# Attention stage: low halves, retrieval sum and constant row on VectorE, rounding on ScalarE, the sum by an accumulating DMA

**Trace summary.** How to read it: one execution, slowest core, us unless ns; L and a number is a source line. 1 busy time by engine, 2 the same in 40 slices (tenths; PEclk the granted TensorE clock), 3 DMA queues, 4 the chain that set the end, 5 groups by cost and what they waited for, 6 DMA issues and landing times. The chain is left out here.

```text
span 1358.0 us, 18831 instructions
## 1 busy us (share of the span) xinstructions
PE 955.6 (70%) x4926; PEld 781.9 (58%) x4926; DVE 1154.3 (85%) x2347; ACT 723.7 (53%) x1723; POOL 1029.4 (76%) x877
## 2 busy tenths in 40 slices
PE   5796868778686868678786620088777777777775
PEld 4575656566565656566565510076666666666664
DVE  3879999999999999999999899967667676676664
ACT  3676666666565666666575410045454454454443
POOL 3799989898998989899998610057777777777776
PEclk8888888878788888888788765589999999999998
DMA  5122132212212221221222150035555454554554
GB/s 153 32 67 84 41 99 82 73 65 84 89 40 98 82 98 40 97 83 42 89 83 76 64 170 0 0 77 87 87 86 88 83 90 84 86 88 83 89 89 61
DMA packets 85890, 105.53 MB, mean 78 GB/s; under 512 B 8777, under 2 KB 78946, under 8 KB 85858
## 3 DMA queue, kind: packets, MB, share of 16 engines
q0 software_dynamic: 26624, 39.86, 17.3%
q1 hardware_dynamic: 59234, 65.30, 14.7%
HBM read 47.47 MB, written 57.67 MB: 77 GB/s over the span
## 5 line engine op out<-in xcount | busy, mean ns | idle before, releaser
L380 PE MATMUL bank<-xn_split,w_split 128*128 128x512 f32 x1152 | 355.5, 469 | 168.3 <-POOL xn_split L870 154.8
L380 PEld LDWEIGHTS bank<-xn_split,w_split 128*128 128x128 f32 x1152 | 258.3, 231 | 240.9 <-issue 130.8
L945 POOL DMA_INDIRECT out_x<-trig,ids_out x128 | 204.0, 1594 | 63.9 <-DVE trig L843 37.4
L930 POOL DMA_INDIRECT trig<-xn_rows,ids_in x128 | 128.1, 1000 | 58.5 <-issue 29.4
L437 PE MATMUL bank<-xn_split,w_split 128*128 (+1 forms) x768 | 169.2, 356 | 0.2 <-ACT retr_sq L563 0.2
L510 ACT ACTIVATE row_area<-x_sb,shift,rstd 128x256 f32<-128x256 f32 x128 | 70.0, 594 | 177.3 <-POOL shift L884 177.3
L410 PE MATMUL bank<-wo_c,retr 128*128 128x257 f32 x512 | 143.6, 404 | 10.8 <-ACT proj L541 10.8
L691 DVE TENSOR_TENSOR_SCAN w_nat<-restart,bound 128x1024 f32<-128x1024 f32 x64 | 146.7, 2292 | 1.2
L893 POOL TENSOR_TENSOR base_sb<-x_sb,row_area 128x512 f32<-128x512 f32 x64 | 142.4, 2224 | 0.0
L569 ACT ACTIVATE w_split<-bank 128x256 fp32r<-128x256 f32 x128 | 49.0, 383 | 161.4 <-PE bank L460 161.4
L437 PEld LDWEIGHTS bank<-xn_split,w_split 128*128 128x128 f32 x768 | 130.5, 191 | 0.7 <-ACT retr_sq L563 0.6
(11 more groups left out here) (126 smaller groups left out, 2432.5 us busy)
## 6 DMA issues: line engine op xcount, KB each, us to landing
xn_rows<-row_area SPq DMA_DIRECT2D x16, 1408.0 KB, 6.6
x_sb<-in_L_attn_x SPq DMA_DIRECT2D x64, 256.0 KB, 2.8
out_x<-base_sb SPq DMA_DIRECT2D x32, 512.0 KB, 3.5
row_area<-in_L_ffn_Wqkv SPq DMA_DIRECT2D x8, 384.0 KB, 8.3
trig<-xn_rows,ids_in POOLq DMA_INDIRECT x128, 3.0
out_x<-trig,ids_out POOLq DMA_INDIRECT x128, 3.8
logit_rows<-lg_sb SPq DMA_DIRECT2D x64, 16.0 KB
frac<-logit_rows SPq DMA_DIRECT2D x2, 512.0 KB, 3.9
```

Of the source, the lines that this page charges most:

```text
L380: mm = pe.matmul(bank[:, :], w_split[:, n, c, wp, f * P:(f + 1) * P], part[:, j, c, :], start=(g + c == 0), stop=(g + c == 3))
L930: nc.gpsimd.indirect_dma_start(out=xg[:, g, :], out_offset=None, in_=xn_rows, in_offset=bass.IndirectOffsetOnAxis(ap=ids_in[:, m:m + 1].bi ...
L945: nc.gpsimd.indirect_dma_start(out=out_rows, out_offset=bass.IndirectOffsetOnAxis(ap=ids_out[:, m:m + 1].bitcast(U32), axis=0), in_=xp[:, ...
```

**Old kernel.**

| what | before |
|---|---|
| median of 3 runs | 1360.63 us (1359.7 to 1360.92) |
| span of the profiled execution | 1358.0 us |
| busy: TensorE, VectorE, ScalarE, GpSimd | 955.6, 1154.3, 723.7, 1029.4 us |
| busy from 920 us to the end: TensorE, VectorE, ScalarE, GpSimd | 332.3, 295.3, 211.4, 323.7 of 438 us |
| VectorE busy, 800 to 860 us (top-k) | 58.4 of 60 us |
| longest waits, 200 to 680 us | ScalarE L510 for GpSimd L884 121.5 us; TensorE L380 for GpSimd L870 114.0 us; ScalarE L533 for GpSimd L903 47.7 us |

**Computes.**

```python
xn = layernorm(x)                                   # no gain, no bias
key, value, query = xn @ Wk.T + bk, xn @ Wv.T + bv, xn @ Wq.T + bq
key_phase   = tanh(key   @ Wkp.T + bkp) * phase_scale
query_phase = tanh(query @ Wqp.T + bqp) * phase_scale
mem_real = cumsum(value * cos(key_phase))           # within chunks of 64 tokens
mem_imag = cumsum(value * sin(key_phase))
retrieved = (mem_real * cos(query_phase) + mem_imag * sin(query_phase)) / 16
attn = xn + layernorm(retrieved, ln_g, ln_b) @ Wo.T + bo
out  = x + attn + experts(xn)    # top-k tokens of each expert, small attention, scatter-add
```

**Change tried.**

- GpSimd no longer makes the low halves, the retrieval sum, `shift`, x plus xn and the constant row. It scales each tile of `x` in place to x(1 + rstd) + shift, two tiles per unit, still takes the powers, and issues one accumulating DMA per half.
- VectorE takes the low half straight from PSUM (`rest_of_pair`), the retrieval sum, `shift`, `rstd_plus`, and adds the constant row in the operation that scales the projected row. It writes that to `attn_sb`. It no longer rounds.
- ScalarE rounds the phase (`whole`) and no longer copies the transposed pair to `xn_stage`.
- The scaled x is stored to the output by SyncE, two tiles at a time, and `attn_sb` is added to it in memory by the accumulating DMA. The next tiles of x are loaded after that store has landed.
- `turned` has one buffer in place of two, and the order of operations within a step changes on ScalarE, VectorE and GpSimd.

```diff
...
-                if has(s, 2, UNITS - 6):
-                    xb = 2 * k + (m - 2) // 4
-                    sp.wait_ge(base1_done, 8 * k + m - 1)
-                    load_x(xb + 2, ((m - 2) // 4) % 2, (m - 2) % 4)
-                if m % 2 == 0 and has(s, 8, UNITS + 7):
-                    h_b, j = 2 * k + (m - 8) // 4, ((m - 8) // 2) % 2
-                    sp.wait_ge(final_done, 4 * (4 * k + (m - 8) // 2) + 4)
-                    sp.dma_start(out_tiles[h_b][:, TPH * j:TPH * j + TPH, :],
-                                 base_sb[:, ((m - 8) // 4) % 2, TPH * j:TPH * j + TPH, :]).then_inc(out_out[j], 16)
+                if has(s, 0, UNITS):
+                    sp.wait_ge(base_done, 2 * u + 2)
+                    settle(sp, sp_passed)
+                    sp.dma_start(out_tiles[b][:, 2 * (m % 4):2 * (m % 4) + 2], x_sb[:, slot, 2 * (m % 4):2 * (m % 4) + 2]
+                                 ).then_inc(base_out[m % 2], 16)
+                if has(s, 1, UNITS + 1):
+                    mq = (m - 1) % 8
+                    sp.wait_ge(base_out[mq % 2], 16 * (4 * k + (m - 1) // 2) + 16)
+                    settle(sp, sp_passed)
+                    if has(s, 1, UNITS - 7):
+                        load_x(2 * k + (m - 1) // 4 + 2, mq // 4, mq % 4)
...
                     wait(pe, xn_done, 2 * q + 10)
-                    wait(pe, hi_done, q + 4)
+                    wait(pe, lo_done, q + 4)
...
-                if has(s, -3, PAIRS + 1):
-                    qslot = (mq // 4 + 1) % 2
-                    if mq % 4 == 0:
-                        wait(act, xn_out[qslot], 16 * (k + ((m - 1) // 4 + 1) // 2))
-                    wait(act, base1_done, u - 4)
-                    wait(act, shift_done, q + 5)
-                    for t in range(2):
-                        nc.scalar.activation(xn_sb[:, qslot, 2 * (mq % 4) + t, 0:D],
-                                             x_sb[:, qslot, 2 * (mq % 4) + t, :], ACT.Identity,
-                                             bias=shift[:, mq % 2, t:t + 1], scale=rstd[:, mq % 2, t:t + 1]
-                                             ).then_inc(xn_done, 1)
-                if has(s, 0, UNITS):
-                    wait(act, frac_done, u - 1)
-                    for n, (bank, ready) in enumerate(((ps[0], k_mm), (ps[1], q_mm))):
-                        act.wait_ge(ready, u + 1)
-                        nc.scalar.activation(tanhs[:, m % 2, n, :], bank[:, :], ACT.Tanh,
-                                             bias=kq_bias[:, n, f:f + 1]).then_inc(tanh_done, 1)
...
                                          bias=halfpi[:, 0:1]).then_inc(trig_done, 1)
+                if has(s, 0, UNITS):
+                    for n, (bank, ready) in enumerate(((ps[0], k_mm), (ps[1], q_mm))):
+                        act.wait_ge(ready, u + 1)
+                        nc.scalar.activation(tanhs[:, m % 2, n, :], bank[:, :], ACT.Tanh,
+                                             bias=kq_bias[:, n, f:f + 1]).then_inc(tanh_done, 1)
+                    if s is not None and s < 1:
+                        act.wait_ge(fold_done, 4)
+                    act.wait_ge(tanh_done, 2 * u + 2)
+                    nc.scalar.activation(whole[:, :], tanhs[:, m % 2].rearrange("p n t -> p (n t)"), ACT.Identity,
+                                         bias=round_col[:, 0:1], scale=turns[:, f:f + 1]).then_inc(whole_done, 1)
...
+                if has(s, -3, PAIRS + 1):
+                    qslot = (mq // 4 + 1) % 2
+                    if mq % 4 == 0:
+                        wait(act, xn_out[qslot], 16 * (k + ((m - 1) // 4 + 1) // 2))
+                    wait(act, shift_done, q + 5)
+                    for t in range(2):
+                        nc.scalar.activation(xn_sb[:, qslot, 2 * (mq % 4) + t, 0:D],
+                                             x_sb[:, qslot, 2 * (mq % 4) + t, :], ACT.Identity,
+                                             bias=shift[:, (mq + 4) % 8, t:t + 1], scale=rstd[:, mq % 2, t:t + 1]
+                                             ).then_inc(xn_done, 1)
...
                     wait(act, tp_mm, q + 5)
-                    wait(act, lo_done, q + 3)
-                    both = ps[4][:, :].rearrange("p (c d) -> p c d", c=2)
-                    nc.scalar.activation(xn_stage[:, mq % 2], both, ACT.Copy).then_inc(stage_done, 1)
-
-                    nc.scalar.activation(xn_hi[:, mq // 2 % 2, :, mq % 2 * D:(mq % 2 + 1) * D], both, ACT.Copy
+                    nc.scalar.activation(xn_hi[:, mq // 2 % 2, :, mq % 2 * D:(mq % 2 + 1) * D],
+                                         ps[4][:, :].rearrange("p (c d) -> p c d", c=2), ACT.Copy
                                          ).then_inc(hi_done, 1)
...
+            def rest_of_pair(q, mq):
+                place = (slice(None), mq // 2 % 2, slice(None), slice(mq % 2 * D, (mq % 2 + 1) * D))
+                wait(dve, hi_done, q + 1)
+                nc.vector.tensor_tensor(xn_lo[place], ps[4][:, :].rearrange("p (c d) -> p c d", c=2),
+                                        xn_hi[place].bitcast(F32), ALU.subtract).then_inc(lo_done, 1)
...
-                def final(t):
-
-                    mf = m - (7 if first else 8)
-                    mh = (mf // 2) % 2
-                    row = base_sb[:, (mf // 4) % 2, TPH * mh + t, :]
-                    nc.vector.scalar_tensor_tensor(out=row, in0=proj[:, mh, t, 0:D],
-                                                   scalar=rstd2[:, mh, t:t + 1], in1=row,
-                                                   op0=ALU.mult, op1=ALU.add).then_inc(final_done, 1)
-
+                if has_shift:
+                    ring = (m + 3) % 8
+                    wait(dve, rstd_done, u + 4)
+                    nc.vector.scalar_tensor_tensor(out=shift[:, ring, :], in0=mv[:, (m + 1) % 2, :, 0], scalar=-1.0,
+                                                   in1=rstd[:, (m + 1) % 2, :], op0=ALU.mult, op1=ALU.mult
+                                                   ).then_inc(shift_done, 1)
+                    wait(dve, base_done, 2 * u - 8)
+                    nc.vector.tensor_scalar(rstd_plus[:, ring, :], rstd[:, (m + 1) % 2, :], 1.0, None, ALU.add
+                                            ).then_inc(plus_done, 1)
+                if has_lo:
+                    rest_of_pair(u + 2, (m + 2) % 8)
                 if has_pair:
                     wait(dve, x_in[slot][m % 4], 16 * (k + (m // 4 + 1) // 2) + 16)
                     for t in range(2):
                         nc.vector.bn_stats(bn[:, m % 2, t, :], x_sb[:, slot, 2 * (m % 4) + t, :]).then_inc(bn_done, 1)
-                if has_unit:
-                    if s == 1:
-                        wait(dve, frac_done, 1)
-                    wait(dve, tanh_done, 2 * u + 2)
-                    nc.vector.tensor_scalar(whole[:, :], both, turns[:, f:f + 1], ROUND, ALU.mult, ALU.add
-                                            ).then_inc(whole_done, 1)
-                if has_pair:
-                    wait(dve, shift_done, u + 3)
-                    dve.wait_ge(bn_done, BN0 + 2 * u + 10)
-                    settle(dve, dve_passed)
-                    for t in range(2):
-                        nc.vector.bn_aggr(mv[:, m % 2, t, :], bn[:, m % 2, t, :]).then_inc(mv_done, 1)
-                if has_unit:
-                    wait(dve, trig_done, 2 * u - 2)
-                    dve.wait_ge(whole_done, u + 1)
-                    nc.vector.scalar_tensor_tensor(
-                        out=frac[:, m % 2].rearrange("p n t -> p (n t)"), in0=both, scalar=turns[:, f:f + 1],
-                        in1=whole[:, :].bitcast(I16).rearrange("p (t w) -> p t w", w=2)[:, :, 0],
-                        op0=ALU.mult, op1=ALU.subtract).then_inc(frac_done, 1)
-                if has_final:
-                    if first:
-                        wait(dve, base_done, 8 * k + m - 5)
-                        wait(dve, rstd2_done, 4 * k + (m - 7) // 2 + 1)
-                    final(0 if first else 2)
                 if has_stats:
                     h, mh = 4 * k + (m - 6) // 2, ((m - 6) // 2) % 2
                     total, total_sq = proj[:, mh, :, D], proj[:, mh, :, D + 1]
                     wait(dve, proj_done, 4 * h + 4)
                     nc.vector.scalar_tensor_tensor(out=m_sq[:, :], in0=total, scalar=1.0 / (D * D), in1=total,
                                                    op0=ALU.mult, op1=ALU.mult).then_inc(msq_done, 1)
+                if has_pair:
+                    dve.wait_ge(bn_done, BN0 + 2 * u + 10)
+                    settle(dve, dve_passed)
+                    for t in range(2):
+                        nc.vector.bn_aggr(mv[:, m % 2, t, :], bn[:, m % 2, t, :]).then_inc(mv_done, 1)
+                if has_stats:
+                    wait(dve, msq_done, h + 1)
+                    nc.vector.scalar_tensor_tensor(out=var2[:, :], in0=total_sq, scalar=1.0 / D, in1=m_sq[:, :],
```

(130 more changed lines are left out.)

29 lines of the change are left out of this document (16 added, 13 removed).

**After the run.** Run time went up by 1.7%.

The kernel after took 1383.18 us (1382.29 to 1384.73), the kernel before 1360.78 us beside it: a ratio of 1.0172, interval 1.0158 to 1.0187. It is slower by 22 us.

A forecast was written before the change was run, and what follows sets the result against it. VectorE was taken to bound the attention stage: 9.8 us a unit quiet, 10.2 with contention, 10.4 with in-order waits, against 11.75; 1.35 us times 64 units saves 86 us, giving 1275 us, range 1240 to 1315.

The forecast's parts named there:

- 10.4 us a unit: Attention stage: predicted time per unit after the change, against 11.75 us before; the 1.35 us saved times 64 units gives 86 us.
- The contention: Attention stage: without GpSimd's four large two-input operations, most of VectorE falls to quiet durations, such as the product from 2.31 to 1.22 us.
- VectorE's operations for a unit: Attention stage: VectorE's quiet durations, less the rounding, plus retrieval sum and low half, make 9.8 us, or 10.2 with some contention.
- the engines wait for one another in order: Attention stage: with TensorE at 9.1 us and ScalarE at 8.0 us busy, in-order waiting takes the unit from 10.2 to 10.4 us.
- The step from a unit to the whole kernel: Attention stage: 1.35 us saved per unit times 64 units is 86 us, all on the path; other stages stay as they are.
- The strongest way to the other side: Attention stage: GpSimd's scalings and accumulating-DMA descriptors keep VectorE contended, 12.45 us a unit and 1405 us; slower had chance 0.08.
- The rounding's cost: Attention stage: the rounding leaves VectorE, where it took 1.21 us in the mean, and adds about 1.1 us to ScalarE.
- The added traffic and the accumulating DMA: Attention stage: no cost in the main forecast; DMA descriptors appear only in the opposing case, as helping keep VectorE contended.

**Why the prediction was wrong.**

The prediction said 1275 us, 86 us faster, from 10.4 us a unit; measured were 1383 us and 12.3 us a unit (11.75 before). Slower had a chance of 0.08.

**The main cause: the change made ScalarE and TensorE take turns.** It moved ScalarE's scaling of the next pair of rows from the start of ScalarE's step to behind tanh, rounding and square, and it put the rounding (1.24 us) into the same stretch. TensorE transposes those rows ahead of the projection, so it waited 2.9 us a unit in the mean for ScalarE; ScalarE copies the projected tiles ahead of the high half, so it waited for TensorE behind them. 7.46 us of ScalarE and 3.6 us or more of transposes and projection (with the handing over between the engines) stood in series, as one ring: 11.1 us at the least, longer than the 9.3 us that VectorE needed. With nothing changed but the projection placed ahead of the transposes, the kernel took 1205.2 us instead of 1383.2, VectorE was busy 97% of the stretch from 440 to 560 us, and a unit took 9.32 us. With nothing changed but the scaling placed between cosine and tanh it took 1252.8 us; with the rounding back on VectorE 1260.8 us.

**A second part rides on the first: the low clock.** Behind TensorE's waits of up to 3.6 us the projection of two tiles ran in two of the three turns looked at with a mean granted clock of 0.57 to 0.59, mostly at 1.2 GHz, and took 4 us or more instead of 2.6, inside the ring. The Trainium skill, in "TensorE: Matmul & The Clock Gate", section "HAM oscillation — how this bites in real kernels", describes a loop that drops back to the lower level at each wait. The trace agrees, though not at every wait: one of 3.15 us was followed by a projection at full clock. With twelve spare products a unit put into the wait, the granted clock was 1.00 in the same stretch and the kernel took 1319.8 us, 63 us less, for more work. The low clock was not new: the mean over that stretch was 0.84 before and 0.89 after. Before, VectorE paced the stage and hid it; after, it lay in the ring.

**The contention: right.** The prediction said that VectorE's operations would fall to the durations they have while GpSimd is quiet. The product went from 2.20 to 1.23 us, the fraction from 1.72 to 1.30, the projected row from 0.95 to 0.48, the variance column from 1.03 to 0.16. The bound, which reads PSUM, stayed at 1.28 us (1.27 before), the scan at 2.28. The timeline of the kernel before shows what the longer durations were made of:

```profile
441.77 1.57 POOL L893 TENSOR_TENSOR base_sb<-x_sb,row_area 128x512 f32<-128x512 f32 x1
...
442.12 2.31 DVE L703 TENSOR_TENSOR w_nat<-w_nat,trig 128x1024 f32<-128x1024 f32 x1
...
451.11 2.29 DVE L691 TENSOR_TENSOR_SCAN w_nat<-restart,bound 128x1024 f32<-128x1024 f32 x1
...
451.21 3.27 POOL L893 TENSOR_TENSOR base_sb<-x_sb,row_area 128x512 f32<-128x512 f32 x1
...
453.32 1.19 DVE L696 TENSOR_SCALAR var2e<-var 128x4 f32<-128x4 f32 x1
```

GpSimd's sum ended at 443.34 us, and the product, begun during it, ended 1.09 us later. The scan began ahead of the next such sum and kept its 2.29 us; that sum took 3.27 us and ended 1.08 us after the scan, and `var2e`, begun during it, ended with it, within 0.03 us. The Trainium skill, in "SBUF — State Buffer", section "SBUF: two separate sides", says that VectorE with two SBUF inputs and GpSimd take one pair of ports in turn, each for a whole instruction, and that ScalarE has its own; the trace agrees, and ScalarE's absolute value and sine took 1.05 us in both kernels. VectorE's operations for a unit had been summed to 9.8 us, and to 10.2 with some contention left. With the projection ahead of the transposes they add up to 10.1 us by their means, but neighbouring ones overlap by up to 0.1 us, and a unit takes 9.3 us.

**The step that failed: "the engines wait for one another in order", sized at 0.2 us a unit.** The prediction took 10.2 us of VectorE and added 0.2 us for these waits, on the ground that nothing else paced the stage. It checked the busy time of TensorE and ScalarE (9.1, 8.0 us) against VectorE, but did not follow the new order of ScalarE's and TensorE's programs through one turn. The waits were worth 3.0 us: 12.3 against the 9.32 with the order mended. The 10.2 us of VectorE was 0.9 too high, so 10.4 had two errors against each other, and the first was the larger. The step from a unit to the whole kernel held: with 9.32 us in place of 10.4 for each of 64 units, 1275 us becomes 1206, and the run with the order mended took 1205.2. The new order and the durations of before showed all that was needed. From the high half to the scaled rows ScalarE's operations sum to 8.1 us by the means of before (with the rounding at the 1.1 us that the prediction gave it), and TensorE's transposes (0.6) and projection (2.7) follow: 11.4 us, an estimate, above the 10.4 that was taken.

**The strongest way to the other side was named with the wrong mechanism.** It expected 1405 us if VectorE stayed contended. The slower time came near that by coincidence: VectorE was idle for a quarter of the stretch (90 of 120 us busy).

**The rounding's cost.** The rounding was put at 1.21 us saved on VectorE, the mean of before, and that was a contended duration too. At rest it takes 0.75 us there, and 1.24 on ScalarE, which lies in the ring. With nothing changed but the rounding back on VectorE the kernel was 122 us faster. What the placement costs once the projection stands ahead of the transposes, no run shows.

**The added traffic and the accumulating DMA: right that they do nothing.** Without the transfer the kernel took 1384.5 us. The loads of x that now wait for a store did nothing either: VectorE's row statistics, which read them, waited 0.0 us between 200 and 800 us.

The steady stretch alone would make the kernel 36 us slower (0.57 us by 64 units), and the whole is 22 us slower. The difference in profiled span, 22.8 us, divides by the scans of both kernels: from the start to the fifth scan both take the same (85.36 us after, 85.73 before); the next 56 units take 34.5 us more after (to 778.80 against 744.68 us); the last three take 6.6 us less (to 800.63 against 773.15 us); and what follows the last scan takes 4.7 us less. Why the last two parts are shorter was not followed up.

**What to carry to other kernels.**

When work moves off the engine that paces a stage, the next bound can be a ring through the fixed orders of two other engines, and no engine's busy time shows it: follow one turn of the new order wait by wait, and add up the pieces in series. In a kernel of in-order engines, place what another engine waits for as early as its inputs allow, and place work whose inputs are ready ahead of work that waits. When the trace shows an engine idle before its wait and another idle right after, the two taking turns, change the order before the division of work: here one move of a block in TensorE's program turned a loss of 22 us into a gain of 155.

**What the runs showed of the hardware that was not expected.**

- Small operations suffer from contention as much as large ones: `var2e`, four columns, took 1.18 us in the mean between 200 and 680 us before and 0.16 after, and GpSimd's `shift`, two columns, ran 2.25 us beside VectorE's scan of 2.29.
- Added work can make a ring faster: twelve spare products a unit raised TensorE's mean granted clock from 0.89 to 1.00 between 440 and 560 us and took 1.1 us off a unit.
- The rounding by a scale and a bias over 1024 columns took 1.24 us on ScalarE, against 1.05 for an absolute value of the same size, and 0.75 on VectorE at rest.
